# The LSTM's new cell written to PSUM for its tanh and once more to SBUF; the seed copy of half 1 moved behind the tanh

### Which function is being tuned?

```python
xz = jnp.einsum('ntd,dk->ntk', x, Wx) + b
def step(carry, xz_t):
    prev_h, prev_c = carry
    z = xz_t + prev_h @ Wh
    ai, af, ao, ag = jnp.split(z, 4, axis=1)
    i, f, o = sigmoid(ai), sigmoid(af), sigmoid(ao)
    g = jnp.tanh(ag)
    next_c = f * prev_c + i * g
    next_h = o * jnp.tanh(next_c)
    return ((next_h, next_c), next_h)
...
mid = gelu(x @ base_down + (x @ a2) @ b2.T)      # per sample: a1, b1, a2, b2
out = mid @ base_up.T + (mid @ b1) @ a1.T
return x + out
```

### What does the change do?

The cell of each half is written to a PSUM tile, which the tanh reads. A new operation, keep_cells, makes both cells once more, in SBUF, for the products of the next step; it stands between the two hidden states of the step. To allow one operation over both halves, the gates and products of the halves now lie in one tile each. ScalarE's seed copy of half 1 is issued behind the two tanh of the cell instead of ahead of the tanh of gate o.

```diff
@@ -110,9 +110,11 @@
 
         h_first = sb("h_first", [P, NM, B])
 
-        gates = [[sb(f"gates{i}_{m}", [P, 4 * B]) for m in range(NM)] for i in range(2)]
+        gates_both = [sb(f"gates{i}", [P, NM, 4 * B]) for i in range(2)]
+        gates = [[g[:, m, :] for m in range(NM)] for g in gates_both]
         gate_o = sb("gate_o", [P, NM * B])
-        prod = [sb(f"prod{m}", [P, 2 * B]) for m in range(NM)]
+        prod_both = sb("prod", [P, NM, 2 * B])
+        prod = [prod_both[:, m, :] for m in range(NM)]
         h_t = [sb(f"h_t{i}", [P, NM, TB, 32]) for i in range(2)]
 
         xp = [sb(f"xp{i}", [P, NM, P]) for i in range(2)]
@@ -131,6 +133,7 @@
         x_bank = [psum(f"x_bank{i}") for i in range(2)]
         tanc_bank = psum("tanc")
         tanc = [tanc_bank[:, 0:B], o_bank[:, 2 * OC:2 * OC + B]]
+        cell = [tanc_bank[:, B:2 * B], z_bank[1][:, 2 * GC:2 * GC + B]]
         zt = [z_bank[m][:, GC:2 * GC] for m in range(NM)]
         zt_o = o_bank[:, OC:2 * OC]
         mid_bank, up_bank = (aux, x_bank[0]), (out_bank, x_bank[1])
@@ -410,8 +413,7 @@
 
                     def tanh_cell(m):
                         act.wait_ge(cell_ready[m], n)
-                        act.activation(tanc[m], gates[(s + 1) % 2][m][:, 3 * B:4 * B], ACT.Tanh,
-                                       scale=0.5).then_inc(tanc_ready[m], 1)
+                        act.activation(tanc[m], cell[m], ACT.Tanh, scale=0.5).then_inc(tanc_ready[m], 1)
 
                     gates_of(0)
                     if more:
@@ -419,12 +421,11 @@
                             act.wait_ge(seed_loaded[ahead.par], (ahead.turn + 1) * (16 * NQ))
                         seed_bank(ahead.par, s_next, 0)
                     gates_of(1)
-                    if more:
-                        seed_bank(ahead.par, s_next, 1)
                     tanh_o()
                     tanh_cell(0)
                     tanh_cell(1)
                     if more:
+                        seed_bank(ahead.par, s_next, 1)
                         act.wait_ge(ht_ready[1], n + 1)
                         seed_o(ahead.par, s_next)
 
@@ -841,8 +842,13 @@
 
             def new_cell(s, m, n):
                 dve.wait_ge(prod_ready[m], n)
-                dve.scalar_tensor_tensor(gates[(s + 1) % 2][m][:, 3 * B:4 * B], prod[m][:, B:2 * B], 0.5,
+                dve.scalar_tensor_tensor(cell[m], prod[m][:, B:2 * B], 0.5,
                                          prod[m][:, 0:B], ALU.mult, ALU.add).then_inc(cell_ready[m], 1)
+
+            def keep_cells(s):
+
+                dve.scalar_tensor_tensor(gates_both[(s + 1) % 2][:, :, 3 * B:4 * B], prod_both[:, :, B:2 * B], 0.5,
+                                         prod_both[:, :, 0:B], ALU.mult, ALU.add)
 
             def new_hidden(k, s, m, n):
                 dve.wait_ge(tanc_ready[m], n)
@@ -894,6 +900,7 @@
                     cell_products(s, 1, n)
                     new_cell(s, 1, n)
                     new_hidden(k, s, 0, n)
+                    keep_cells(s)
                     new_hidden(k, s, 1, n)
 
                     if s == 0 and a:
```

### What does the profiler show before the change?

One profiled execution on the slowest core, in us unless ns is written; L12 is line 12 of the kernel. 1 busy time (PEld: TensorE's weight loads), 2 busy tenths in 40 slices (PEclk: granted clock), 3 DMA queues, 4 the chain that ended last, 5 costly groups with the idle time before them and its releaser, 6 DMA issues.

```text
span 608.4 us, 33942 instructions
## 1 busy us (share of the span) xinstructions
PE 589.4 (97%) x14092; PEld 437.7 (72%) x14092; DVE 476.1 (78%) x2549; ACT 375.6 (62%) x2154; POOL 49.6 (8%) x96
## 2 busy tenths in 40 slices
PE   8697999999999999999999999999999999999997
PEld 5564667777777777777777777777777777777886
DVE  2576787888888888888888888888888888888773
ACT  1364566666666666666666666666666666666663
POOL 5001320000000000000000000000000000000000
PEclk9799899999999999999999999999999999999999
DMA  7889340232322123333212233321223333123301
GB/s 193 218 222 307 62 59 13 38 56 56 56 56 39 39 37 56 55 56 56 42 38 34 56 56 55 55 48 34 34 54 56 56 55 53 32 31 46 56 20 29
DMA packets 32139, 39.73 MB, mean 65 GB/s; under 512 B 3905, under 2 KB 29809, under 8 KB 30962
## 3 DMA queue, kind: packets, MB, share of 16 engines
q1 hardware_dynamic: 31282, 36.51, 30.7%
q0 software_dynamic: 704, 1.05, 1.1%
HBM read 16.05 MB, written 4.19 MB: 33 GB/s over the span
## 4 chain that ended last, share of the span: by engine, by line
PE 95%; issue 1%; DMA 1%; POOL 1%; DVE 1%; SPq 0%; ACT 0%; POOLq 0%; ACTq 0%
PE z L676 36%; PE x_bank L480 19%; PE z_o L676 9%; PE aux L506 8%; PE out_bank L530 7%; PE aux L491 3%; PE aux L458 3%; PE out_bank L562 2%; PE aux L513 2%; PE out_bank L605 2%; DMA seed<-proj 1%; PE out_bank L551 1%; PE x_bank L551 1%; PE x_bank L506 0%; DMA x_nat<-in_x 0%
## 5 line engine op out<-in xcount | busy, mean ns | idle before, releaser
L676 PE MATMUL z<-wh,h_t 128*16 128x96 f32 x8160 | 237.2, 249 | 3.7 <-issue 3.3
L676 PEld LDWEIGHTS z<-wh,h_t 128*16 128x16 f32 x8160 | 152.8, 96 | 112.4 <-DVE h_t L849 80.4
L829 DVE STREAM_TRANSPOSE z<-z 128x96 f32<-128x96 f32 x512 | 152.6, 298 | 73.9 <-PE z L676 50.0
L401 ACT ACTIVATE gates<-z 128x48 f32<-128x48 f32 x512 | 107.6, 210 | 123.2 <-DVE z L829 123.0
L480 PE MATMUL x_bank<-wx,x_t 128*128 128x256 f32 x512 | 156.6, 394 | 0.5 <-ACT x_t L333 0.5
L339 ACT ACTIVATE z<-seed 128x96 f32<-128x96 f32 x512 | 127.5, 249 | 5.8 <-DMA seed<-proj 5.8
L676 PE MATMUL z_o<-wh,h_t 128*16 128x64 f32 x4080 | 104.9, 219 | 0.3 <-issue 0.3
L839 DVE SCALAR_TENSOR_TENSOR prod<-gates 128x32 f32<-128x32 f32 x512 | 98.1, 192 | 0.0
L343 ACT ACTIVATE z_o<-seed 128x64 f32<-128x64 f32 x256 | 58.3, 228 | 60.3 <-DVE h_t L849 60.3
L844 DVE SCALAR_TENSOR_TENSOR gates<-prod 128x16 f32<-128x16 f32 x512 | 84.6, 165 | 8.7
L480 PEld LDWEIGHTS x_bank<-wx,x_t 128*128 128x128 f32 x512 | 81.3, 197 | 6.0 <-issue 1.7
(11 more groups left out here) (123 smaller groups left out, 441.7 us busy)
## 6 DMA issues: line engine op xcount, KB each, us to landing
seed<-proj SPq DMA_DIRECT2D x128, 128.0 KB, 4.3
w<-in_L_cond_W SPq DMA_DIRECT2D x4, 2048.0 KB, 10.7
x_nat<-in_x SPq DMA_DIRECT2D x32, 128.0 KB, 4.3
out<-y_nat SPq DMA_DIRECT2D x32, 128.0 KB, 4.3
wx<-in_L_cond_Wx SPq DMA_DIRECT2D x2, 512.0 KB, 5.5
wh<-in_L_cond_Wh SPq DMA_DIRECT2D x2, 256.0 KB, 6.9
wh<-in_L_cond_Wh SPq DMA_DIRECT2D x1, 512.0 KB, 5.9
w_bias<-in_L_cond_bias POOLq DMA_DIRECT2D x4, 128.0 KB, 6.0
```

The source lines that it names most:

```text
L401: act.activation(gates[s % 2][m][:, 0:3 * B].rearrange("p (g b) -> p g b", b=B), zt[m].rearrange("p (g c) -> p g c", c=C)[:, :, 0:B], ACT. ...
L676: ins = pe.matmul(dst, h_prev[:, kc, :], rhs, start=False, stop=(kc == 1), skip_group_check=True)
L829: dve.transpose(zt[m], z_bank[m][:, 0:GC]).then_inc(turned[m], 1)
```

### How fast was the old version?

| what | value |
|---|---|
| time, median of 3 runs | 608.72 us (607.85 to 609.86) |
| profiled execution | 610.4 us, span 608.4 us |
| TensorE (PE) busy | 589.4 us, 97% |
| VectorE (DVE) busy | 476.1 us, 78% |
| ScalarE (ACT) busy | 375.6 us, 62% |
| granted TensorE clock, mean | 0.992 |
| new cell, L844 | x512, mean 165 ns |
| tanh of the cell, L413 | x256 each half, mean 183 and 187 ns |
| seed copy of z, L339 | x512, mean 249 ns |

### What was predicted before the run?

The prediction took the loop of 256 LSTM steps, with half 1's chain setting each step, as the bound. 10 ns net off the chain, 255 times, takes 2.5 us off 608.7: 606 us, between 598 and 620.

### What happened to the run time?

The edit hardly moved the run time (-0.33%).

Side by side, 20 runs each, the kernel before took 609.7 us and the changed one 607.4 us, medians. The ratio is 0.9967, with a 95% interval of 0.9957 to 0.9978: faster by 0.33%, or 2.0 us by the ratio (the two medians are 2.3 us apart). (The 608.72 us ahead of the prediction was the median of three runs.) The profiled execution took 607.91 us with a span of 605.7 us, where the span before was 608.4 us. The mean granted clock was 0.992 in the execution before and 0.994 in the one after, so these two spans alone don't measure the change.

The account below looks back on a forecast made before the run.

Parts of the forecast that it names:

- Half 1, not half 0, sets the step: LSTM step loop: the chain runs through half 1's cell, tanh and hidden state to TensorE; gain taken 255 times.
- 10 ns a step net, from a dearer write and a cheaper read: Half 1's cell and tanh: PSUM write 5 to 20 ns more, tanh 10 to 30 ns less; 10 ns net.
- Moving the seed copy gains next to nothing: ScalarE, half 1's seed copy: off the chain, because the tanh at 304.42 waits for the cell, not for ScalarE.
- The seed reaches TensorE just ahead of the matmuls that need it: Moved seed copy of half 1: starts at 304.52, reaches TensorE near 304.83, just ahead of the loads at 304.86.
- The way to a slower kernel by a late seed: TensorE's half 1 matmuls, ready before the hidden state, wait for the seed: 0.05 us a step, 621 us; slower overall 0.30.
- The second making of the cells fits into VectorE's wait: VectorE between the hidden states: one more operation of about 0.19 us, 304.42 to 304.61, inside the wait for the tanh.
- The forecast's way to 621 us: VectorE's extra work pushes the last hidden state (or the seed comes late): 0.05 us a step; slower overall 0.30.

### Why was the prediction right, and which steps of it were not?

The forecast was 606 us, 2.5 us less than before or a ratio of 0.996; the kernel came to 607.4 beside 609.7, a ratio of 0.9967 (0.9957 to 0.9978), 2.0 us less. The main cause of the gain: the tanh of half 1's cell reads PSUM in place of SBUF and takes 168 ns where it took 187, while the cell's write to PSUM takes VectorE 182 ns in place of 175; both are on the chain of seven steps in eight, and those of half 0 are not. With only half 1's cell in PSUM the ratio was 0.9970 (0.9956 to 0.9985), with only half 0's 0.9999 (0.9978 to 1.0019).

- *Half 1, not half 0, sets the step.* Right in seven steps of eight. It had been read off TensorE's pause, which ends when the hidden state of half 1 lands. The two runs with one half each show it: 2.204 us a step with half 1 in PSUM, 2.213 with half 0, where the kernel before has 2.210 and the changed one 2.203. But the forecast took the gain 255 times. From the first to the second hidden state of a block TensorE's own projection work sets the step: its loads begin 0.34 us behind the start of half 0's hidden state and not 0.22, and don't pause for half 1. This step went from 2.211 to 2.221 us while the others went from 2.210 to 2.200 (medians). That TensorE's work is the cause is read from the trace; no run took that work away. It fits that with the second making of the cells behind the hidden state of half 1, where the step ahead of this one was 2.43 us and so gave TensorE time, this one was 2.200 too.

- *10 ns a step net, from a dearer write and a cheaper read.* Right in both signs and near in the sum, with some luck. The write was put at 5 to 20 ns more and cost 7, the read at 10 to 30 ns less and gave 19, so 12 net. With the 3 ns that the seed move costs, the 10 ns of seven steps in eight come out. With the eighth step the mean over 80 steps fell by 7 ns (176.81 to 176.22 us in all), which makes 1.9 us in 255 steps. The luck: for the read the forecast had no row, and for the write it set 164 ns, a mean over both halves' cells, against the 171 ns of the hidden state. With one half's cell in PSUM and the other's in SBUF, half 1's takes 175 ns in SBUF and half 0's 157, so 164 and 171 said nothing of what a write to PSUM costs half 1. The Trainium skill's VectorE: DVE Perf Modes page, under its heading on the TRN2 errata, lists ScalarE at 224 cycles plus the elements with an SBUF source and at 172 with a PSUM source, with the result in SBUF; by that, as an estimate at the 1.2 GHz it gives, the read would save 43 ns. The trace agrees on the direction, and its 19 ns (with the result in PSUM) are what counts.

- *Moving the seed copy gains next to nothing.* Right; it even costs a little. The move alone gave a ratio of 0.9998 (0.9979 to 1.0018), and a step of 2.213 us against 2.210 before (medians). The kernel with the move and only half 0's cell in PSUM had 2.213 as well. What makes these 3 ns stays open, and they are too few to show in the kernel's time.

- *The seed reaches TensorE just ahead of the matmuls that need it.* This step failed, without harm to the time. It took the matmuls that TensorE resumes with for those of half 1's z. The kernel's order list pairs (source half, z half) as (0, 0), (1, 0), (0, 1), (1, 1): the second group takes the hidden state of half 1 into the z of half 0, and only the third touches the bank that the late seed fills. In the profile after, the seed copy ends at 302.33 + 0.25 = 302.58. The hidden state of half 1 lands at 302.45 + 0.17 = 302.62, and the loads go on behind it. The windows of 0.04 us over TensorE's L677 (PE, weight loads as PEld, clock, DMA share, GB/s) show that:

```profile
302.48:302.52 0.04, 0.04 (x8) 0.04 (x8) 1.00 0.69 231
302.52:302.56 0.04, 0.04 (x8) 0.01 (x2) 1.00 0.74 256
...
302.64:302.68 0.04, 0.04 (x10) 0.01 (x2) 1.00 0.39 128
302.68:302.72 0.04, 0.04 (x9) 0.04 (x8) 1.00 0.36 128
```

  The first eight loads of the step took from 302.40 to about 302.53, so the third group begins some 0.13 us behind 302.66, near 302.79. The seed is then there for 0.2 us already. The way to a slower kernel by a late seed was therefore much less likely than the forecast had it.

- *The second making of the cells fits into VectorE's wait.* Right, and by little. With it behind the hidden state in all steps but the last of a block the step stayed at 2.202 us (ratio 0.9975, 0.9961 to 0.9989), and the tanh of half 1 and its hidden state started 201 ns apart in both kernels, so it costs nothing that shows between the hidden states. With a second such operation in the gap the gain was gone: 610.17 us beside 609.24, ratio 1.0014 (1.0001 to 1.0028). The forecast's way to 621 us, 0.05 us a step by VectorE's extra work, thus had the direction right, but even a second operation cost only 0.014 us a step.

The forecast never spoke of what else the seed move does. The cell of half 1 now lies in the PSUM bank that the seed copy of half 1 writes. Ahead of the tanh, ScalarE's copy would stand unordered against VectorE's write of the cell to that bank; behind it, it is ordered by the cell's own semaphore. That is read from the code. The Trainium skill's PSUM — Partial Sum Buffer page has, under "PSUM bank collisions raise a hardware error", that two engines must not touch the same bank and the same 32 partitions at once, even in different columns. No run here shows such a meeting: the cell in PSUM with the seed at its old place wasn't tried.

### What carries over to other kernels?

In a chain of many small operations, look where each operand lies: here one tanh of 16 columns was 19 ns shorter from PSUM than from SBUF, and a duplicate of the data for the other reader cost nothing that showed, as the engine that made it was waiting anyway. Such a gain counts only on the half or lane that arrives last, so find that one first, by taking the consumer's own order of waits from the code, tuple by tuple. And look at every step of a period, not at one: of eight steps here one was set by TensorE's other work, and it gave back what another had gained. When an operation is put into a gap, look both at the room behind it and at what another engine starts at that moment: the same operation was free in one place and cost 5.5 us in the next (613.39 against 607.86 us).

### What did the runs show of the hardware that was not expected?

- An operation of VectorE that reads and writes SBUF took 0.56 us in place of 0.18 when it started together with GpSimd's addition of two SBUF tiles (two additions, 1.02 us). It ended at 298.95 + 0.56 = 299.51, 0.05 us behind the first addition, which took 0.53 (298.93 + 0.53 = 299.46). VectorE's evacuation from PSUM that started at 299.43, beside the second addition, took its usual 0.41 us. Of the 256 such operations 30 took 0.53 to 0.57 us, all beside such an addition. Once per block of eight steps, that made one step 2.43 us instead of 2.20 and the kernel 613.39 us (ratio 1.0058, 1.0039 to 1.0077); with that one operation moved ahead of the hidden state that releases GpSimd the ratio was 0.9975 (0.9961 to 0.9989). By the Trainium skill's SBUF — State Buffer page, "SBUF: two separate sides", VectorE and GpSimd share a pair of ports under an exclusive lock, which a VectorE operation with two SBUF inputs takes against a GpSimd operation that reads SBUF. The trace agrees: both inputs of the slow operation lie in SBUF, and one input of the evacuation lies in PSUM. The changed kernel has such meetings too, in early blocks where the addition falls elsewhere. Here the products of the gates, all in SBUF, start within an addition:

```profile
84.29 1.04 POOL L952 TENSOR_TENSOR xp<-x_t,h_t 128x128 f32<-128x128 f32 x2
...
84.56 0.36 DVE L840 SCALAR_TENSOR_TENSOR prod<-gates 128x32 f32<-128x32 f32 x1
```

  The first addition takes 0.57 us, to 84.86, and the products end at 84.92, 0.06 us behind it, after 0.36 us in place of 0.19. Beside DMAs that GpSimd issues (from 73.06 us on, 1.57 us for three) the same operation took its usual 0.19.

- The same cell operation reacts to its destination differently in its two places. Half 1's took 182 ns to PSUM and 175 ns to SBUF. Half 0's, which follows a turning of PSUM data, took a mean of 146 ns to PSUM and 157 ns to SBUF. Why half 0's is shorter stays open; it is off the chain.
